# Causal attention on eight cores: key tiles handled in pairs in the softmax

## The diff under test

Two consecutive key tiles form a pair. Their scores go to the two halves of one PSUM bank, and the pairs alternate between the two banks. One exponential, one mask multiplication and one row-sum addition then treat both tiles, 512 columns (256 for the half-width tiles). TensorE is told of a free bank once for each pair and reports it full once. In the order, both score tiles of a pair stand ahead of the first of the two value tiles that follow, and the mask of a pair stands right behind the score tiles of the next pair. The accumulator was one of 256 columns for each of two alternating groups; it is now one of 512 columns, even tiles in one half and odd tiles in the other, and "rb" sums the halves with two float matmuls into one result.

```diff
--- before.py
+++ after.py
@@ -162,9 +162,11 @@
         npr, ne = len(prep), turns_of(g, len(epi), len(steps))
         done = 0
         for n, ms in enumerate(steps):
-            out.append(("S", g, ms))
-            if ms >= 1 and diag(g, ms - 1):
-                out.append(("mk", g, ms - 1))
+            if ms % 2 == 0:
+                out.append(("S", g, ms))
+                out.append(("S", g, ms + 1))
+                if ms >= LAG and diag(g, ms - LAG):
+                    out.append(("mk", g, ms - LAG))
             if ms >= LAG:
                 out.append(("AV", g, ms - LAG))
             while done * len(steps) < ne * (n + 1):
@@ -182,7 +184,7 @@
         if g < 2:
             out.append(("xh", g + 1, 0))
         if diag(g, m_all - 1):
-            out.append(("mk", g, m_all - 1))
+            out.append(("mk", g, m_all - 2))
         if g + 1 < NG:
             out.append(("q", g + 1, 0))
         out.append(("AV", g, m_all - 2))
@@ -196,8 +198,6 @@
             out.append(("q", g + 1, 3))
             for ms in range(LAG):
                 out.append(("S", g + 1, ms))
-                if ms and diag(g + 1, ms - 1):
-                    out.append(("mk", g + 1, ms - 1))
         epi += [[(s, g, 0) for s in turn_] for turn_ in EPI]
     while epi:
         turn()
@@ -223,8 +223,8 @@
             banks = BANKS
         elif stage == "A1":
             banks = [A1_BANKS[ms]]
-        elif stage == "S":
-            banks = [f"S{(MBASE[g] + ms) % 2}"]
+        elif stage == "S" and ms % 2 == 0:
+            banks = [f"S{(MBASE[g] + ms) // 2 % 2}"]
         elif stage == "AV" and ms == 0:
             banks = ["O0", "O1", "O2", "O3"]
         elif stage == "cb":
@@ -442,6 +442,15 @@
             off = (m % PTRING) * GQ
             return ptb[:, off + lo:off + GQ]
 
+        def s_pair(m):
+
+            return f"S{m // 2 % 2}"
+
+        def pair_ap(buf, off, lo):
+
+            return buf[:, off:off + 2 * GQ].rearrange(
+                "p (t q) -> p t q", t=2)[:, :, lo:GQ]
+
         def xs_ap(n):
             return xs[:, (n % XS) * D:(n % XS + 1) * D]
 
@@ -691,16 +700,19 @@
                                      func=AF.Copy).then_inc(free[b], 1)
                     elif stage == "S":
                         m = MBASE[g] + ms
-                        b = f"S{m % 2}"
+                        if m % 2:
+                            continue
+                        b = s_pair(m)
                         lo = 128 if half(g, ms) else 0
                         if m >= PTRING:
-                            e.wait_ge(av_done, m - PTRING + 1)
-                            e.wait_ge(acc_done, m - PTRING + 1)
+                            e.wait_ge(av_done, m - PTRING + 2)
+                            e.wait_ge(acc_done, (m - PTRING) // 2 + 1)
                         e.wait_ge(full[b], after(tag, b))
-                        e.activation(out=pt_ap(m, lo),
-                                     in_=bank_of(b)[:, lo:256],
-                                     func=AF.Exp, scale=SCALE,
-                                     bias=cst[:, 1:2]).then_inc(free[b], 1)
+                        e.activation(
+                            out=pair_ap(ptb, (m % PTRING) * GQ, lo),
+                            in_=pair_ap(psS[int(b[1])], 0, lo),
+                            func=AF.Exp, scale=SCALE,
+                            bias=cst[:, 1:2]).then_inc(free[b], 1)
                     elif stage in ("h0", "h1", "h2", "h3"):
                         i = int(stage[1])
                         bank, b = eb(tag)
@@ -926,37 +938,37 @@
                         e.engine_nop().then_inc(xk_rdy, 1)
                     elif stage == "mk":
                         m = MBASE[g] + ms
-                        b = f"S{m % 2}"
+                        b = s_pair(m)
                         lo = 128 if ms % 4 >= 2 else 0
                         if m == 0:
                             e.wait_ge(small_in, 16 * 6)
                             e.wait_ge(bfc_in, 16)
 
                         e.wait_ge(free[b], after(("S", g, ms), b))
-                        pt = pt_ap(m)[:, lo:lo + 128]
+                        pt = pair_ap(ptb, (m % PTRING) * GQ, 0)[
+                            :, :, lo:lo + 128]
                         e.tensor_mul(
                             out=pt, in0=pt,
-                            in1=masks[:, (ms % 2) * 128:(ms % 2 + 1) * 128],
+                            in1=masks[:].rearrange("p (t q) -> p t q", t=2),
                         ).then_inc(mask_done, 1)
-                    elif stage == "AV":
+                    elif stage == "AV" and ms % 2 == 0:
                         m = MBASE[g] + ms
-                        b = f"S{m % 2}"
+                        b = s_pair(m)
                         lo = 128 if half(g, ms) else 0
                         e.wait_ge(free[b], after(("S", g, ms), b))
-                        a = acc[:, (g % 2) * GQ + lo:(g % 2 + 1) * GQ]
+                        a = pair_ap(acc, 0, lo)
+                        pt = pair_ap(ptb, (m % PTRING) * GQ, lo)
                         e.drain()
                         if ms == 0:
-                            if g >= 2:
-
-                                t2 = ("rb", g - 2, 0)
+                            if g:
+
+                                t2 = ("rb", g - 1, 0)
                                 b2 = eb(t2)[1]
                                 e.wait_ge(full[b2], after(t2, b2))
-                            e.tensor_copy(out=a, in_=pt_ap(m)).then_inc(
+                            e.tensor_copy(out=a, in_=pt).then_inc(acc_done, 1)
+                        else:
+                            e.tensor_add(out=a, in0=a, in1=pt).then_inc(
                                 acc_done, 1)
-                        else:
-                            e.tensor_add(out=a, in0=a,
-                                         in1=pt_ap(m, lo)).then_inc(
-                                             acc_done, 1)
                     elif stage == "rb":
                         bank, b = eb(tag)
                         e.wait_ge(full[b], after(tag, b))
@@ -1220,16 +1232,19 @@
                             for j in range(2, 4):
                                 b2 = eb(("q", g, j))[1]
                                 e.wait_ge(free[b2], after(("q", g, j), b2))
-                        claim(tag, b)
+                        if m % 2 == 0:
+                            claim(tag, b)
+                        so = (m % 2) * GQ
                         for c in range(NCH):
                             ko = slot * NCH * KT + (ms % 4) * D + c * 128
                             qo = (g % 2) * NCH * GQ + c * GQ
                             mm = e.matmul(
-                                out=bank_of(b)[:, lo:256],
+                                out=bank_of(b)[:, so + lo:so + GQ],
                                 lhsT=ktile[:, ko:ko + 128],
                                 rhs=qp[:, qo + lo:qo + GQ],
                                 start=c == 0, stop=c == NCH - 1)
-                        mm.then_inc(full[b], 1)
+                        if m % 2:
+                            mm.then_inc(full[b], 1)
                     elif stage == "AV":
                         m = MBASE[g] + ms
                         slot, nth = KV_AT[g, ms]
@@ -1239,10 +1254,11 @@
                             e.wait_ge(xk_rdy, 4 * slot + ms % 4 + 1)
                         else:
                             e.wait_ge(v_in[slot], 16 * (nth - 1))
-                        sb_ = f"S{m % 2}"
-                        e.wait_ge(free[sb_], after(("S", g, ms), sb_))
+                        sb_ = s_pair(m)
+                        e.wait_ge(free[sb_],
+                                  after(("S", g, ms - ms % 2), sb_))
                         if diag(g, ms):
-                            e.wait_ge(mask_done, MASKS[g, ms])
+                            e.wait_ge(mask_done, MASKS[g, ms - ms % 2])
                         for c in range(NCH):
                             if ms == 0 and c % 2 == 0:
                                 claim(tag, f"O{c // 2}")
@@ -1256,11 +1272,13 @@
                         mm.then_inc(av_done, 1)
                     elif stage == "rb":
                         bank, b = eb(tag)
-                        e.wait_ge(acc_done, MBASE[g] + 4 * (g + 1))
+                        e.wait_ge(acc_done, MBASE[g] // 2 + 2 * (g + 1))
                         claim(tag, b)
                         e.matmul(out=bank[:, 0:256], lhsT=onesf[:],
-                                 rhs=acc[:, (g % 2) * GQ:(g % 2 + 1) * GQ],
-                                 start=True, stop=True).then_inc(full[b], 1)
+                                 rhs=acc[:, 0:GQ], start=True, stop=False)
+                        e.matmul(out=bank[:, 0:256], lhsT=onesf[:],
+                                 rhs=acc[:, GQ:2 * GQ], start=False,
+                                 stop=True).then_inc(full[b], 1)
```

## The program it belongs to

```python
def attn(x, Wq, Wk, Wv, Wfc, bfc):                  # x: (4, 8192, 1024)
    q, k, v = x @ Wq, x @ Wk, x @ Wv
    scores = q @ k.T / 32                           # causal: -inf above the diagonal
    out = softmax(scores) @ v
    return layernorm(out + v) @ Wfc + bfc

x = x + layernorm(attn(layernorm(x)))
x = x + layernorm(ffn(layernorm(x)))                # base, shared and 2 of 6 routed low-rank experts
```

## Where the time went without the edit

| | |
|---|---|
| Median of 3 runs | 1793.67 us (1792.55 to 1811.23) |
| The profiled execution | 1789.33 us |
| Its span on the slowest core | 1787.8 us |
| Spans of the eight cores | 1773.1 to 1787.8 us |
| Granted TensorE clock, share of full speed | 0.949 to 0.956 |
| TensorE (PE) busy | 1562.4 us, 87% |
| Its weight loads (PEld, overlapped) | 1244.5 us, 70% |
| VectorE (DVE) busy | 801.1 us, 45% |
| ScalarE (ACT) busy | 693.0 us, 39% |
| Score matmuls (line 1227), 4352 | 557.5 us |
| Value matmuls (line 1250), 4352 | 564.4 us |
| Chain that ended last, by engine | PE 70%, DVE 10%, DMA 8%, DVE queue 4%, issue 4%, ACT 2% |

### Its profile

One profiled execution on the slowest core, in us unless ns is written; L12 is line 12 of the kernel. 1 busy time (PEld: TensorE's weight loads), 2 busy tenths in 40 slices (PEclk: granted clock), 3 DMA queues, 4 the chain that ended last, 5 costly groups with the idle time before them and its releaser, 6 DMA issues.

```text
span 1787.8 us, 39612 instructions; the slowest of 8 cores (1773.1 to 1787.8 us)
## 1 busy us (share of the span) xinstructions
PE 1562.4 (87%) x13316; PEld 1244.5 (70%) x13316; DVE 801.1 (45%) x1669; ACT 693.0 (39%) x1595; POOL 109.2 (6%) x196
## 2 busy tenths in 40 slices
PE   4767675878888899999999999999999999999973
PEld 1556444656676777787888778878888888888851
DVE  1556552644435352727353545444345324234333
ACT  2444342343334344443444434434434333333322
POOL 3111010010000000000000000000000000000000
PEclk9988887989899999999999999999999999999987
DMA  7555334372338273583917827728737546636710
GB/s 208 177 191 167 125 117 142 113 190 89 118 88 260 79 230 113 176 262 122 284 37 262 271 102 243 230 90 285 258 146 247 199 148 240 244 118 248 246 39 24
DMA packets 67457, 309.57 MB, mean 173 GB/s; under 512 B 8655, under 2 KB 8783, under 8 KB 44736
## 3 DMA queue, kind: packets, MB, share of 16 engines
q1 hardware_dynamic: 39168, 209.73, 35.2%
q0 software_dynamic: 28096, 97.30, 17.4%
HBM read 254.92 MB, written 50.33 MB: 171 GB/s over the span
## 4 chain that ended last, share of the span: by engine, by line
PE 70%; DVE 10%; DMA 8%; DVEq 4%; issue 4%; ACT 2%; ACTq 0%; POOL 0%; POOLq 0%; SPq 0%
PE psO L1250 22%; PE psS L1227 21%; PE psE L1360 6%; PE psE L1274 6%; PE psE L1305 5%; PE psE L1203 5%; DMA s_xs<-xkv 3%; DVE s_rinv L964 1%; DVE s_tmp L976 1%; DMA s_xs<-wqt 1%; PE psE L1176 1%; DVE s_xh L984 1%; DVEq L947 1%; DMA s_xs<-wv 1%; DMA s_xh<-kscr 1%
## 5 line engine op out<-in xcount | busy, mean ns | idle before, releaser
L1250 PE MATMUL psO<-s_ptb,s_vtile 128*128 128x256 bf16 (+1 forms) x4352 | 564.4, 274 | 29.1 <-DVE s_ptb L937 18.9
L1227 PE MATMUL psS<-s_qp,s_ktile 128*128 128x256 bf16 (+1 forms) x4352 | 557.5, 273 | 19.6 <-ACT s_qp L690 15.3
L1227 PEld LDWEIGHTS psS<-s_qp,s_ktile 128*128 128x128 bf16 x4352 | 415.8, 99 | 97.7 <-issue 24.3
L1250 PEld LDWEIGHTS psO<-s_ptb,s_vtile 128*128 128x128 bf16 x4352 | 423.2, 100 | 85.4 <-issue 32.0
L700 ACT ACTIVATE s_ptb<-psS,s_cst 128x256 bf16<-128x256 f32 (+1 forms) x544 | 252.3, 466 | 377.2 <-PE psS L1227 356.3
L957 DVE TENSOR_TENSOR s_acc<-s_acc,s_ptb 128x256 f32<-128x256 f32 (+1 forms) x528 | 220.2, 417 | 317.5 <-ACT s_ptb L700 273.2
L1274 PE MATMUL psE<-s_xh,s_wv 128*128 128x256 bf16 x1024 | 126.1, 279 | 11.0 <-DVE s_xh L984 8.7
L1360 PE MATMUL psE<-s_bw,s_xnT 128*128 128x512 bf16 x512 | 124.9, 388 | 6.2 <-DVE s_xb L1115 6.2
L1305 PE MATMUL psE<-s_wfc,s_hT 128*128 128x512 bf16 x512 | 119.6, 379 | 2.1 <-DVE s_cbc L889 2.1
L1274 PEld LDWEIGHTS psE<-s_xh,s_wv 128*128 128x128 bf16 x1024 | 102.5, 100 | 26.3 <-issue 12.1
L1203 PE MATMUL psE<-s_xh,s_wa 128*128 128x256 bf16 x768 | 98.8, 285 | 22.6 <-DMA s_xh<-kscr 19.3
(11 more groups left out here) (137 smaller groups left out, 1207.2 us busy)
## 6 DMA issues: line engine op xcount, KB each, us to landing
s_ktile<-kscr SPq DMA_DIRECT2D x84, 1024.0 KB, 6.0
s_vtile<-vscr SPq DMA_DIRECT2D x84, 1024.0 KB, 9.6
s_xs<-xkv POOLq DMA_DIRECT2D x64, 512.0 KB, 8.1
s_xb<-xq POOLq DMA_DIRECT2D x32, 512.0 KB, 8.6
out<-s_xb POOLq DMA_DIRECT2D x32, 512.0 KB, 3.9
vscr<-s_xk SPq DMA_DIRECT2D x48, 256.0 KB, 8.7
kscr<-s_ks SPq DMA_DIRECT2D x48, 256.0 KB, 6.0
s_xh<-kscr POOLq DMA_DIRECT2D x12, 512.0 KB, 4.5
```

Source lines behind the costliest of these rows:

```text
L1227: mm = e.matmul(out=bank_of(b)[:, lo:256], lhsT=ktile[:, ko:ko + 128], rhs=qp[:, qo + lo:qo + GQ], start=c == 0, stop=c == NCH - 1)
L1250: mm = e.matmul(out=psO[:, c * GQ + lo:(c + 1) * GQ], lhsT=vtile[:, vo:vo + 128], rhs=pt_ap(m, lo), start=ms == 0 and c % 2 == 0, stop=las ...
```

## Forecast, written ahead of the run

TensorE, busy for 87% of the span, was taken to bound the kernel. The terms -8 - 8 + 11 + 5 summed to 0 against 1793.67 us, leaning slightly down for fewer waits and drains: 1791 us, range 1770 to 1814.

## Timing with the edit

Run time went up by 1.1%.

The changed kernel takes 1807.26 us (median of 20 runs) against 1788.96 us of the kernel before in the same comparison. The ratio is 1.0113, with a 95% interval of 1.0096 to 1.013: it is slower by some 20 us. Disturbed executions are left out of every ratio here.

A forecast was written before the change was run, and what follows sets the result against it.

The forecast's parts named there:

- later masks and unevenly spaced turns: In VectorE's order and the epilogue: masks come later with two score tiles as cover, turns are unevenly spaced; 5 us lost together.
- one more score tile ahead of the first value tile: At odd groups, the moved fourth score tile covers about 1 us of each of eight mask waits; 8 us gained.
- second broadcast matmul: In the row-sum broadcast: two float matmul pairs instead of one add about 11 us over 16 groups to TensorE's own path.
- dearest way to lose: VectorE's backlog exceeds two score tiles; 32 paired masks and some epilogue transposes each stall TensorE 0.8 us, giving 1820 us.
- helpers' savings: Pairing removes some 70 us on ScalarE and 35 to 40 us on VectorE; little was expected to reach the end.
- 8 us, 0.45%: Share of the cheaper paired helper instructions expected to reach the end, in the crowded early groups: perhaps 8 us gained.

## Looking back

### Why the prediction was wrong

The prediction was 1791 us, a ratio of 0.9985, and it gave no more than 18% to a loss of over 1%. The kernel became 1.13% slower.

**The main cause is the order of the list, not the paired instructions.** The change puts both score tiles of a pair ahead of a value tile and leaves the other value tile alone at the odd step. Between two steps' turns of the epilogue, and pieces of key preparation, stand by turns three tiles' matmuls and one, where there were always two. With both value tiles moved to the odd step, so that two tiles stand there each time, the ratio falls from 1.0113 to 0.9996, about 21 us of 1790 with an uncertainty of some 6. The kernel before with only the order of the change measured 1.0116, and with the order evened 0.9965. The pairing of exponential, mask and addition is in the first two kernels and not in the last two; the loss follows the gaps. The edit also gives the masks a step more of time. With the masks moved ahead of the turns in both kernels, even gaps still took the ratio from 1.0086 to 1.0014.

**The failed step** is the sum's treatment of the order. It put 5 us on later masks and unevenly spaced turns together, without a working, and set 8 us of gain against them for one more score tile ahead of the first value tile. The order by itself was thus to gain 3 us. Measured by itself it cost 1.16%, about 21 us (interval 5 to 36), and evening its gaps took back all of that and more. What counted was not how busy the helpers are (39% and 45% before), but how many matmuls stand between a helper's order and TensorE's need of its result. A gap of one value tile shows it. This is TensorE's timeline of the changed kernel in group 8 (start, duration, engine, line, operation; in brackets the idle time and what ended it). Line 1292 is a turn's matmuls, line 1266 a value tile, line 1308 the sums of the squares of that turn's result:

```profile
807.22 1.91 PE L1292 MATMUL psE<-s_xh,s_wv 128*128 128x256 bf16 x16
808.96 1.04 PE L1266 MATMUL psO<-s_ptb,s_vtile 128*128 128x256 bf16 x8
810.56 0.54 PE L1308 MATMUL psE<-s_onesb,s_sq 128*128 128x1 bf16 x16 [0.56 <-ACT s_sq L728]
```

and ScalarE's in the same stretch, the copy and the square of that result:

```profile
809.22 0.60 ACT L725 ACTIVATE s_hT<-psE 128x512 bf16<-128x512 f32 x1 [1.93 <-PE psE L1292]
809.72 0.59 ACT L728 ACTIVATE s_sq<-psE 128x512 bf16<-128x512 f32 x1
```

The copy and the square are done 1.18 us after the last matmul of line 1292, and another 0.25 us pass until line 1308 starts. One value tile covers 0.87 us of this, so TensorE stands for 0.56 us. In the kernel before a score tile and a value tile stood there, with no wait:

```profile
787.84 1.91 PE L1274 MATMUL psE<-s_xh,s_wv 128*128 128x256 bf16 x16
789.59 1.04 PE L1227 MATMUL psS<-s_qp,s_ktile 128*128 128x256 bf16 x8
790.46 1.04 PE L1250 MATMUL psO<-s_ptb,s_vtile 128*128 128x256 bf16 x8
791.34 0.54 PE L1290 MATMUL psE<-s_onesb,s_sq 128*128 128x1 bf16 x16
```

The long gap on the other side gives nothing back: a wait that two tiles already covered cannot be covered twice. So the loss appears where turns are dense: groups 8 to 11 took 462.4 us before, 468.2 after and 463.9 with even gaps, while groups 12 to 15, with mostly one turn in two tiles, took 542.9, 542.8 and 542.9. Of the 5.8 us in groups 8 to 11, 1.5 are the second broadcast matmul: so much less they took without it.

**In the early groups the waits are longer, and the lost time is more than the wait.** In group 3 TensorE had done a pair's score tiles at 232.3 us and waited 4.74 us for a mask: ScalarE had three weight chunks ahead of the exponential, and VectorE four operations of turns and preparation ahead of the mask (its timeline, changed kernel):

```profile
233.43 1.28 DVE L1023 SCALAR_TENSOR_TENSOR s_xb<-s_av,s_sc_a,s_xb 128x1024 f32<-128x1024 f32 x1 [0.31 <-issue]
234.81 0.75 DVE L1013 SCALAR_TENSOR_TENSOR s_av<-psE,s_sc_a,s_cbc 128x512 f32<-128x512 f32 x1
235.48 0.14 DVE L861 TENSOR_SCALAR s_wst<-s_wst 128x1 f32<-128x1 f32 x1
235.70 0.75 DVE L884 TENSOR_SCALAR s_bw<-s_xs,s_wst 128x1024 bf16<-128x1024 f32 x1
236.64 0.29 DVE L950 TENSOR_TENSOR s_ptb<-s_ptb,s_masks 128x256 bf16<-128x256 bf16 x1 [0.19 <-issue]
```

The windows around this wait give each stretch, its length, PE's busy time first and the granted clock as the third number from the end; below them stand TensorE's own rows:

```profile
228.00:232.20 4.20, 4.20 (x32) 2.88 (x30) 0.89 (x2) 3.03 (x7) 0.00 (x0) 1.00 0.00 0
232.20:236.50 4.30, 0.15 (x2) 0.00 (x0) 3.62 (x6) 2.41 (x5) 0.56 (x1) 0.99 0.21 60
236.50:239.90 3.40, 2.82 (x13) 1.58 (x14) 2.21 (x5) 0.50 (x2) 0.53 (x1) 0.50 0.65 233
240.00:243.00 3.00, 1.21 (x12) 0.68 (x10) 1.81 (x4) 1.15 (x2) 0.00 (x0) 1.00 0.00 0
...
228.71 1.89 PE L1323 MATMUL psE<-s_wfc,s_hT 128*128 128x512 bf16 x8
...
237.08 1.01 PE L1266 MATMUL psO<-s_ptb,s_vtile 128*128 128x128 bf16 x8 [4.74 <-DVE s_ptb L950]
237.89 2.87 PE L1323 MATMUL psE<-s_wfc,s_hT 128*128 128x512 bf16 x8
240.60 0.61 PE L1266 MATMUL psO<-s_ptb,s_vtile 128*128 128x128 bf16 x8
```

TensorE was idle for nearly all of the second window and works at half clock, 1.2 GHz, in the third. The Trainium skill's page "TensorE: Matmul & The Clock Gate" (section "What's actually happening") says that an idle array falls to half rate; this trace agrees, with 0.50 after the wait. Eight matmuls of line 1323 took 2.87 us there against 1.89 before the wait, and a half-width value tile 1.01 us against 0.61 after it, so the wait of 4.74 us cost about 1.4 us more.

How much of the loss is clock can be estimated from the profiled executions, one of each kernel. TensorE's span is split into idle time, the part of its busy time that half clock cost (half of the busy time at a granted clock of 0.50) and the rest. These are means over the cores, in us; two cores of the changed kernel that show stretches at 0.81 are left out.

| Kernel | Idle | Cost of half clock | Rest of busy time | Span |
|---|---|---|---|---|
| Before | 220.9 | 57.4 | 1502.0 | 1780.3 |
| Changed | 227.5 | 61.1 | 1509.9 | 1798.5 |
| Changed, gaps even | 216.6 | 53.5 | 1507.6 | 1777.7 |
| Before, order of the change alone | 232.6 | 59.3 | 1505.3 | 1797.2 |

So of the 21 us that even gaps give back, some 11 are idle time and some 8 half clock. The second figure is rough: the time at 0.50 runs from 170 to 207 us over the changed kernel's six cores.

**It is not the masks by themselves.** The prediction's dearest way to lose was 32 paired masks, and some transposes, each late by 0.8 us. The waits for masks did rise, from 18.9 to 24.6 us. With the masks alone moved ahead of the turns they fell to 8.8 us, but the time only to 1.0086 (1.0056 to 1.0117), whose interval overlaps that of the change; waits elsewhere grew as much. With even gaps, moving the masks too brought nothing (1.0014 against 0.9996).

**What was right.** The second broadcast matmul was put at 11 us, and its row has 10.0. With it left out the ratio fell by 0.7 points, from 1.0113 to 1.0041, some 13 us with an uncertainty of about 5. This is the second real cost of the change, but the traces put it lower. Groups 8 to 15 were 3.2 us shorter without it, 0.40 us a group. The timeline of group 8's end agrees:

```profile
832.81 0.59 PE L1279 MATMUL psE<-s_acc,s_onesf 128*128 128x256 f32 x2
833.24 1.91 PE L1215 MATMUL psE<-s_xh,s_wa 128*128 128x256 bf16 x16
```

The next matmuls start 0.43 us after it does, while its own record is longer. Over 16 groups that is about 7 us.

The helpers' savings (69 us of exponentials, 47 us of additions) mostly vanished into their idle time, as said. What pairing gained besides is not shown: even gaps with pairs and both broadcast matmuls measured 0.9996, even gaps without either 0.9965. With the broadcast at 0.4% to 0.7%, the paired instructions are worth between 0.1% and 0.4%, with an uncertainty as large; 8 us, 0.45%, were forecast.

The 8 us expected from one more score tile ahead of the first value tile, 1 us for each odd group, came out far smaller in the changed kernel. In odd group 9 that wait for the first mask fell from 1.44 to 1.06 us (first the kernel before, then the changed one):

```profile
818.67 2.36 PE L1227 MATMUL psS<-s_qp,s_ktile 128*128 128x256 bf16 x24 [0.94 <-ACT s_qp L690]
822.46 1.03 PE L1250 MATMUL psO<-s_ptb,s_vtile 128*128 128x256 bf16 x8 [1.44 <-DVE s_ptb L937]
...
838.32 2.80 PE L1241 MATMUL psS<-s_qp,s_ktile 128*128 128x256 bf16 x32 [0.95 <-ACT s_qp L699]
842.18 1.91 PE L1266 MATMUL psO<-s_ptb,s_vtile 128*128 128x256 bf16 x16 [1.06 <-DVE s_ptb L950]
```

The fourth score tile of an odd group is the last of the diagonal block and needs only 128 of the 256 columns. Four tiles take 2.80 us where three took 2.36, so it covers 0.44 us and not 1. The longer broadcast is not the reason: with one broadcast matmul the wait is still 1.07 us.

The Trainium skill's page "Perfetto Trace Analysis" (section "Optimizing Scalar/DVE Operations") says that grouping small operations can pay if the helper engine is saturated, and that breaking them up may help where an unsaturated one makes others wait. Here VectorE and ScalarE are 42% and 35% busy, so by this the larger instructions would be the suspects. The runs do not bear that out: single instructions in the same uneven order were as slow (1.0116).

### What to carry to other kernels

When two tiles are taken together, look first at what the new order does to the spacing of everything interleaved with them. In this kernel work that needs an answer from another engine wanted the same number of matmuls ahead of it each time, and one short gap cost what the long gap beside it could not return. Moving one value tile of each pair so that the gaps were even again took back 1.2%; moving the masks earlier, or making the helpers' work cheaper, did not. Price an added matmul on the bounding engine by the time until the next one starts: the second broadcast matmul's own row said 10 us, the starts in the timeline 7, and the runs 13 with an uncertainty of 5.

### What the runs showed of the hardware

One thing was not expected at this size: a wait of 4.74 us was followed by 3.4 us at a granted clock of 0.50, and the sixteen matmuls behind it took about 1.4 us longer than the same work at full clock. Such a stall of TensorE is paid a second time by the matmuls behind it.
